# Two transformer blocks on one core: another order of the turns on four engines, with lags up to seven

## The chip, the cores and the metric

The kernel runs on one core of a Trainium2 chip. The metric is the device time of one execution in microseconds (us). Several executions of the kernel before were timed, and one more was profiled. The engines named in the text are TensorE (PE; its weight loads are PEld), VectorE (DVE), ScalarE (ACT), GpSimd (POOL) and SyncE (SP), whose queue issues nearly all DMAs.

## The reference, cut to what matters

32 sequences of 32 rows with 144 features pass through two blocks in float32. Each block has the same frame; the modulation comes from a condition vector `c` of each sequence.

```
sh1, sc1, g1, sh2, sc2, g2 = split(silu(c) @ Wa + ba, 6)
x = x + g1 * attn(ln(x) * (1 + sc1) + sh1)
x = x + g2 * mlp (ln(x) * (1 + sc2) + sh2)
```

Block 0: causal attention within a sequence, 16 heads of 9 features, keys over the 32 rows; MLP 144 to 576 to 144 with silu. Block 1: the attention is over the 16 heads of one row (a 16 x 16 table per row), and its MLP has an exact gelu.

## The kernel before, in words

The 1024 rows are 8 tiles of 128 rows; X holds all of them in SBUF, rows on the partitions. Each tile goes through some 60 steps on four engines. The four layer norms are numbered 0 to 3: before attention 0, MLP 0, attention 1, MLP 1. For norm i the steps are `statistics` (L588) and `variance` (L592) on DVE, `inverse_root` on POOL (L358, L360), `centre` (L601) and `modulate` (L610) on DVE, `transpose_norm` on PE (L892) and `copy_norm` on ACT (L433). Then:

- attention 0: `values` (L906) and `queries_keys` (L922) on PE; `spread_values`, `copy_queries`, `spread_keys` on ACT; `causal_scores` on PE (L939), `causal_max` and `causal_shift` on DVE (L629, L633), `exp_causal` on ACT, `transpose_probs` on PE (L950), `copy_probs` on ACT, `weigh_values` on PE (L961), `causal_sum_inverse` and `causal_context` on DVE, `transpose_context` on PE, `copy_context` on ACT, `project0` on PE (L977), `gate` 0 (L617) and `residual` 0 (L623) on DVE;
- MLP 0: `hidden` 0 on PE (L994), `tanh_hidden` on ACT, `silu_hidden` on DVE (L650), `mlp_out` 0 on PE (L1007), `gate` 1 and `residual` 1 on DVE;
- attention 1: `qkv1` on PE (L1016), `copy_qkv` on ACT; products of queries and keys (L236, pieces 0 to 2 on POOL, piece 3 on DVE), their sums (`sum_scores`, L670), `heads_max`, `heads_shift` on DVE, `exp_heads` on ACT, products with the values (L244, the same split), `sum_values` (L696), `heads_context`, two 32 x 32 block transposes (L707, L712) on DVE, `project1` on PE (L1029), `gate` 2 and `residual` 2 on DVE;
- MLP 1: `hidden` 1 (L994), `gelu_hidden` (L495), `mlp_out` 1 (L1007), `gate` 3, `residual` 3, and the tile's output DMA.

Nothing plans at run time. Each engine runs its own `turn(i, have)`, a list of steps written out by hand; `have(lag)` says that tile i - lag exists, and the step is issued for it. `pipeline` repeats the turn for i = 0 to TILES + MAX_LAG - 1, fully unrolled. So in one turn every engine works on several tiles at different steps. An engine issues strictly in its list's order; between engines there are only semaphores that count tiles. Most tiles of data are single buffers (`qT`, `Kx`, `p0`, `pT`, `xm`, `th`, `pq`, `pa`), and each PSUM bank serves several steps: `bank_a` norm 0 and queries/keys; `bank_b` norm 1, hidden 0, probabilities, context; `bank_c` hidden 0's last piece, weighed values, project 0; `bank_e` norm 2, qkv, MLP 0's output, hidden 1's last piece; `bank_f` norm 3, hidden 1, project 1, MLP 1's output; `bank_s` values and scores; `bank_d` the centred rows and the sums of attention 1. That a bank may be written again follows in part from an explicit wait, in part from the order of the lists.

At the start PE computes the modulation of tiles 0 and 1 at once (`direct`, L866) and then of all tiles (`modulation`, L877); `modulation` on ACT copies it (L419), and SP writes it to DRAM and reads it back replicated (`keep`, L250, `replicate`, L258).

Of the kernel before, what the change touches and what calls it, by code (L numbers as in the profile page):

```python
# [15 lines left out]
TILES = NSEQ * SEQ // P  # L16
# [16 lines left out]
MAX_LAG = 6  # L33
# [4 lines left out]
WARMUP = 8  # L38

# [63 lines left out]
def build(nc, src, out):  # L103
    ctx = ExitStack()
    with ctx:
# [154 lines left out]

        def first(t):

            return t == 0
# [63 lines left out]
        def _(pool):  # L327
# [48 lines left out]
            def turn(i, have):  # L376

                if have(5):
                    t = i - 5
                    value_products(t, 1)  # L380
                if have(1):
                    t = i - 1
                    inverse_root(t, 0)
                if i == 0:
                    rest_of_setup()
                if have(3):
                    t = i - 3
                    inverse_root(t, 1)
                if have(5):
                    t = i - 5  # L390
                    value_products(t, 2)
                if have(4):
                    t = i - 4
                    score_products(t, 0)
                    score_products(t, 1)
                    score_products(t, 2)
# [6 lines left out]
                if have(5):  # L403
                    t = i - 5
                    inverse_root(t, 3)
# [3 lines left out]
        def _(act):  # L409
# [56 lines left out]
            def exp_causal(t):  # L466
                act.wait_ge(S["dve_s"], t + 1)
# [30 lines left out]
            def turn(i, have):  # L498

                if have(2):  # L500
                    t = i - 2
                    exp_causal(t)
                if have(1):
                    t = i - 1
                    spread_values(t)
                    copy_queries(t)
                if have(2):
                    t = i - 2
                    copy_probs(t)
                if have(1):  # L510
                    t = i - 1
                    spread_keys(t)
                if i == 1:
                    copy_direct(1)
                    modulation(0)
# [3 lines left out]
                if have(2):  # L519
                    t = i - 2  # L520
                    copy_context(t)
                if have(3):
# [8 lines left out]
                if i == 1:  # L531
                    modulation(1)
# [9 lines left out]
                if have(2):  # L542
                    t = i - 2
                    tanh_hidden(t)
            pipeline(act, turn)

        @block.vector
        def _(dve):
# [82 lines left out]
            def causal_shift(t):  # L631
                dve.wait_ge(S["dve_mx"], t + 1)
# [14 lines left out]
            def silu_hidden(t):  # L647

                dve.wait_ge(S["act_th"], t + 1)
# [14 lines left out]
            def sum_scores(t, piece):  # L664
                hs = slice(piece * HG, (piece + 1) * HG)
                if piece < HG - 1:
                    dve.wait_ge(S["pool_pq"], t * POOL_PIECES + (piece + 1) * HG // HP)
# [8 lines left out]
            def heads_shift(t):  # L676
                dve.wait_ge(S["dve_mx1"], t + 1)
# [12 lines left out]
            def sum_values(t, piece):  # L690
                hs = slice(piece * HG, (piece + 1) * HG)
                if piece < HG - 1:
                    dve.wait_ge(S["pool_pa"], t * POOL_PIECES + (piece + 1) * HG // HP)
# [15 lines left out]
            def features_to_rows(t):  # L709

                dve.wait_ge(S["dve_y1"], t + 1)
# [3 lines left out]
            def turn(i, have):  # L715

                if have(0):
                    t = i
                    statistics(t, 0)
                if have(5):  # L720
                    t = i - 5
                    statistics(t, 3)
                    variance(t, 3)
                if have(0):
                    t = i
                    variance(t, 0)
                if have(4):
                    t = i - 4
                    heads_sum(t)
# [3 lines left out]
                if have(0):  # L733
                    t = i
                    centre(t, 0)
                if have(2):
                    t = i - 2
                    gate(t, 0)
                    residual(t, 0)
                if have(5):  # L740
                    t = i - 5
                    modulate(t, 3)
                if have(2):
                    t = i - 2
                    statistics(t, 1)
                if have(4):
                    t = i - 4
                    heads_sum_inverse(t)
                    sum_values(t, 0)
                if have(2):  # L750
                    t = i - 2
                    variance(t, 1)
                if have(4):
                    t = i - 4
                    value_products(t, 3)
                    sum_values(t, 1)
                if have(2):
                    t = i - 2
                    centre(t, 1)
                if have(0):  # L760
                    t = i
                    modulate(t, 0)
                if i == 0:
                    clear_values(1)
                    nc.vector.memset(rest1[:], 0.0).then_inc(S["zeros1"], 1)
                if have(2):
                    t = i - 2
                    modulate(t, 1)
                if have(4):
                    t = i - 4  # L770
                    sum_values(t, 3)
                    sum_values(t, 2)
# [344 lines left out]
```

## Time and profile before

| what | us |
|---|---|
| median of 3 runs | 217.42 (217.34 to 218.3) |
| the profiled execution | 217.01 |
| its span, first to last instruction | 215.2 |
| PE busy in the span | 167.2 |
| DVE busy | 150.7 |
| POOL busy | 107.5 |
| ACT busy | 86.7 |

The profile is one execution. Busy time is the time in which an engine had an instruction under way; the mean granted clock of PE over the span was 0.905 of full speed. The span leaves out what the execution spends before the first and behind the last instruction, 1.8 us here.

### The profile page before, as it was taken

The numbers are of one execution on the slowest core, as the hardware profiler recorded it, in microseconds if no ns is written. First come the engines' busy times: TensorE is split into PE (matmuls) and PEld (weight loads), VectorE is DVE, ScalarE is ACT, GpSimd is POOL, SyncE is SP. The second block draws the span as 40 slices with busy tenths as digits, with TensorE's granted clock in tenths as the row PEclk, the third lists the DMA queues.
The fourth block names the chain that finished last, engine by engine and source line by source line (L and its number), as shares of the span: only waits on it lengthen the run. The fifth ranks groups of instructions, "written<-read, shape, count | busy, mean of one in ns | idle before, by whom it ended". The sixth has DMA issues, their size and how long they took to land.

```text
span 215.2 us, 5485 instructions
## 1 busy us (share of the span) xinstructions
PE 167.2 (78%) x2176; PEld 126.7 (59%) x2176; DVE 150.7 (70%) x398; ACT 86.7 (40%) x195; POOL 107.5 (50%) x183
## 2 busy tenths in 40 slices
PE   7598679699697898969796978796779577438383
PEld 2355458559446766956694668566557445427272
DVE  7612361478699898869977997799699859675401
ACT  2265513524524625841773197237125304421001
POOL 5110110146497299249905990796479369581100
PEclk9799857979969999999999999999999958957859
DMA  6932559999800000000000000000000000000000
GB/s 170 246 137 63 146 189 233 282 235 230 172 2 3 3 0 3 2 17 0 3 3 14 3 0 3 15 3 2 16 1 2 0 17 0 2 13 3 14 0 14
DMA packets 8477, 12.15 MB, mean 56 GB/s; under 512 B 1539, under 2 KB 7171, under 8 KB 8451
## 3 DMA queue, kind: packets, MB, share of 16 engines
q1 hardware_dynamic: 8196, 11.73, 21.4%
q8 instruction: 17, 0.28, 0.6%
q14 instruction: 10, 0.07, 0.1%
q10 hardware_dynamic: 254, 0.07, 0.1%
HBM read 10.98 MB, written 0.81 MB: 55 GB/s over the span
## 4 chain that ended last, share of the span: by engine, by line
PE 44%; DVE 26%; POOL 17%; issue 7%; ACT 3%; POOLq 0%; ACTq 0%; DVEq 0%
POOL pa L244 8%; PE bank_a L922 7%; PE bank_f L1029 5%; PE bank_e L1007 5%; POOL rstd L360 5%; DVE pq L236 3%; PE bank_f L994 3%; DVE X L623 3%; PE bank_f L1007 3%; PE bank_s L906 3%; PE bank_b L994 3%; DVE bank_d L696 3%; PE bank_e L1016 3%; DVE st L588 2%; POOL ve L358 2%
## 5 line engine op out<-in xcount | busy, mean ns | idle before, releaser
L358 POOL TENSOR_TENSOR ve<-mv,epst 128x1 f32<-128x1 f32 x32 | 7.6, 239 | 89.1 <-DVE mv L592 88.9
L236 POOL TENSOR_TENSOR pq<-QKV 128x288 f32<-128x288 f32 x48 | 39.0, 845 | 1.2 <-ACT QKV L486 1.2
L244 POOL TENSOR_TENSOR pa<-P,QKV 128x288 f32<-128x288 f32 x48 | 38.3, 820 | 2.6 <-ACT P L490 2.6
L696 DVE TENSOR_REDUCE bank_d<-pa 128x36 f32<-128x576 f32 x32 | 23.5, 741 | 2.2 <-POOL pa L244 2.0
L670 DVE TENSOR_REDUCE s<-pq 128x64 f32<-128x576 f32 x32 | 23.4, 730 | 1.1 <-POOL pq L236 1.0
L360 POOL TENSOR_TENSOR rstd<-ve,mhalf 128x1 f32<-128x1 f32 x32 | 20.5, 640 | 2.5
L1029 PE MATMUL bank_f<-wp,y 32*32 32x144 f32 (+1 forms) x320 | 12.2, 296 | 10.9 <-DVE X L623 10.9
L617 DVE TENSOR_TENSOR bank_f<-bank_f,MOD 128x144 f32<-128x144 f32 x16 | 5.0, 314 | 20.9 <-PE bank_f L1007 10.7
L994 PE MATMUL bank_f<-xmT,w1m 128*128 128x128 f32 x64 | 15.1, 324 | 3.1 <-ACT QKV L486 1.8
L1029 PEld LDWEIGHTS bank_f<-wp,y 32*32 32x32 f32 (+1 forms) x320 | 9.5, 109 | 12.2 <-DVE X L623 12.0
L601 DVE SCALAR_TENSOR_TENSOR bank_d<-X,mv,MOD 128x144 f32<-128x144 f32 x32 | 11.8, 376 | 6.3 <-ACT MOD L425 5.7
L994 PE MATMUL bank_b<-xmT,w1m 128*128 128x128 f32 x64 | 14.2, 306 | 2.4 <-ACT xmT L433 2.2
L994 PEld LDWEIGHTS bank_f<-xmT,w1m 128*128 128x128 f32 x64 | 11.5, 225 | 5.3 <-ACT QKV L486 3.0
L610 DVE SCALAR_TENSOR_TENSOR xm<-bank_d,rstd,MOD 128x144 f32<-128x144 f32 x32 | 11.6, 364 | 4.3 <-POOL rstd L360 3.8
L994 PE MATMUL bank_f<-xmT,rest 128*128 128x128 f32 x64 | 14.1, 307 | 0.0
L433 ACT ACTIVATE xmT<-bank_f 128x256 f32<-128x256 f32 x8 | 3.1, 384 | 26.6 <-PE bank_f L892 26.6
L1007 PE MATMUL bank_f<-w,hT 128*128 128x144 f32 (+1 forms) x80 | 11.6, 292 | 2.5 <-ACT hT L496 2.5
L994 PE MATMUL bank_b<-xmT,rest 128*128 128x128 f32 x64 | 13.4, 293 | 0.0
L922 PE MATMUL bank_a<-xmT,attn 128*100 128x128 f32 x64 | 13.3, 291 | 0.0
L994 PEld LDWEIGHTS bank_b<-xmT,w1m 128*128 128x128 f32 x64 | 10.6, 208 | 4.4 <-ACT xmT L433 3.9
L460 ACT ACTIVATE Kx<-bank_a,kmask 100x256 f32<-100x256 f32 x32 | 12.5, 480 | 0.0
L922 PE MATMUL bank_a<-xmT,rest 128*100 128x128 f32 x64 | 12.5, 277 | 0.0
(130 smaller groups left out, 402.5 us busy)
## 6 DMA issues: line engine op xcount, KB each, us to landing
MOD<-kept SPq DMA_DIRECT2D x16, 216.0 KB, 5.9
MOD<-kept SPq DMA_DIRECT2D x16, 108.0 KB, 3.4
MOD<-kept SPq DMA_DIRECT2D x24, 54.0 KB, 3.5
wa<-in_wa SPq DMA_DIRECT2D x4, 270.0 KB, 5.4
w<-in_dn SPq DMA_DIRECT2D x2, 360.0 KB, 6.7
w1m<-in_up SPq DMA_DIRECT2D x2, 288.0 KB, 6.0
out<-X SPq DMA_DIRECT2D x8, 72.0 KB, 1.6
X<-in_x SPq DMA_DIRECT2D x1, 432.0 KB, 6.7
```

Of the source, the lines that this page charges most:

```text
L236: return engine.tensor_tensor(pq[:, hs], q.unsqueeze(2).broadcast_to([P, n, H, HD]), k.unsqueeze(1).broadcast_to([P, n, H, HD]), ALU.mult)
L244: return engine.tensor_tensor(pa[:, hs], p.unsqueeze(2).broadcast_to([P, n, HD, H]), v.unsqueeze(1).broadcast_to([P, n, HD, H]), ALU.mult)
L358: nc.gpsimd.tensor_tensor(ve[i][:], mv[i][:, 1:2], epst[:], ALU.add).then_inc(S[f"pool_ve{i}"], 1)
L360: nc.gpsimd.tensor_tensor(rstd[i][:], ve[i][:], mhalf[:], ALU.pow).then_inc(S[f"rstd{i}"], 1)
L460: last = nc.scalar.activation(Kx[:, :, :, h, :].rearrange("p j b k -> p (j b) k"), bank_a[0:HI + GW, 2 * P:4 * P].rearrange("p (a k) -> p ...
L601: nc.vector.scalar_tensor_tensor(u[i], tile(X, t), mv[i][:, 0:1], mod(t, 3 * i + 1), ALU.subtract, ALU.mult).then_inc(S[f"cen{i}"], 1)
L670: nc.vector.tensor_reduce(s1[:, hs], pq[:, hs], axis=AX.X, op=ALU.add).then_inc(S["dve_s1"], 1)
L696: nc.vector.tensor_reduce(o1[:, hs], pa[:, hs], axis=AX.X, op=ALU.add).then_inc(S["dve_o1"], 1)
L922: last = mm(bank_a[0:HI + GW, col:col + P], wqk[k][:, which, j, :], xmT[0][:, k, :], start=k == 0, stop=k == KC - 1)
L994: last = mm(dst, w1[i][k][:, m * P:m * P + cols], xmT[xi][:, k, :], start=k == 0, stop=k == KC - 1)
L1007: last = mm(dst, hT[i][0:r, m, :], w2[i][0:r, m, :], start=m == 0, stop=m == MC - 1)
L1029: last = mm(bank_f[32 * s:32 * s + 32, 0:D], y2[32 * s:32 * s + rows, j, 0:SEQ], wp1[32 * s:32 * s + rows, j, :], start=j == 0, stop=j == 4)
```

## The change

The steps stay the same, and so do their operands. What changes is their order in the four lists, the lags that go with it, and waits that make the new order safe. The number of turns goes from 14 to 15, as `MAX_LAG` is 7. Where turns are cut is a matter of numbering: counted on a common ring, PE's list of before, from `transpose_norm` 1 on (lags in brackets), was

```
before: xT1(3) xT0(1) up0(3) v(1) qk(1) dn1(6) pT(2) dn0(3) av(2) pr1(5) cxT(2) xT2(3) pr0(2) qkv(3) xT3(5) s(1) up1(5)
after:  xT1(3) xT0(1) up1(6) up0(3) qk(1) pr1(5) pT(2) dn0(3) av(2) dn1(6) cxT(2) v(1) pr0(2) xT2(3) xT3(5) s(1) qkv(3)
```

where xT is `transpose_norm`, up `hidden`, dn `mlp_out`, v `values`, qk `queries_keys`, s `causal_scores`, pT `transpose_probs`, av `weigh_values`, cxT `transpose_context`, pr `project`, qkv `qkv1`. In the same numbering ACT's ring changes only by `spread_values`, which moves from ahead of `copy_queries` to behind `copy_context`. POOL's ring of before was ir0, ir1, values 2, scores 0, 1, 2, ir2, values 0, ir3, values 1 (ir is `inverse_root`, the others the products by piece); after it is ir0, ir1, values 2, values 1, scores 1, scores 0, scores 2, ir3, ir2, values 0. DVE's ring is reordered throughout; the new list stands in the diff.

```diff
-MAX_LAG = 6
+MAX_LAG = 7
+POOL_SCORES, POOL_VALUES = (1, 0, 2), (0, 2, 1)
+SCORES, VALUES = (3, 1, 0, 2), (3, 0, 2, 1)
+        def freed(engine, signal, tiles):
+            if tiles > 0:
+                engine.wait_ge(S[signal], min(tiles, TILES))
 (POOL, score_products and value_products)
-                    pool.wait_ge(S["dve_s1"], t * HG)
+                    pool.wait_ge(S["dve_s1"], (t - 1) * HG + SCORES.index(piece) + 1)
-                    pool.wait_ge(S["dve_o1"], t * HG)
+                    pool.wait_ge(S["dve_o1"], (t - 1) * HG + VALUES.index(piece) + 1)
 (waits for the release of a buffer or bank)
+ exp_causal:          freed(act, "pe_pT", t)
+ causal_shift:        freed(dve, "act_p", t)
+ silu_hidden:         freed(dve, "pe_dn0", t)
+ heads_shift:         freed(dve, "act_p1", t)
+ features_to_rows:    freed(dve, "pe_pr1", t)
+ transpose_norm 0:    freed(pe, "act_q", t); freed(pe, "act_k", t)
+ transpose_norm 3:    freed(pe, "dve_x3", t)      (was act_h1)
+ weigh_values:        freed(pe, "dve_h", t)
+ mlp_out 0:           freed(pe, "act_h1", t - 2)
+ mlp_out 1:           freed(pe, "dve_x2", t + 2)
+ project1:            freed(pe, "act_h1", t)      (was dve_x3)
 (DVE's new turn, each with its lag)
+ centre2(4) gate3(7) modulate3(6) modulate2(4) residual3(7) value_products3(5) gate0(3) variance0(1)
+ residual0(3) heads_sum(5) statistics1(3) heads_sum_inverse(5) variance1(3) sum_values3(5) centre1(3)
+ centre0(1) modulate1(3) modulate0(1) sum_values0(5) causal_max(2) sum_values2(5) score_products3(4)
+ sum_values1(5) sum_scores3(4) heads_context(5) sum_scores1(4) heads_to_rows(5) causal_shift(2)
+ features_to_rows(5) sum_scores0(4) silu_hidden(3) sum_scores2(4) statistics0(0) gate2(5) heads_max(4)
+ residual2(5) heads_shift(4) statistics3(5) gate1(3) variance3(5) residual1(3) causal_sum_inverse(2)
+ statistics2(3) causal_context(2) variance2(3) centre3(5)
```

At the start, `queries_keys(0)` now comes ahead of `direct(1)` and `modulation(0)`, and `values(0)` behind them; ACT copies the second modulation only behind `copy_probs(0)`.

## Rows read from the trace of the kernel before

**Rows 1.** The page's 40 slices: the clock granted to PE, in tenths.

```profile
PEclk9799857979969999999999999999999958957859
```

**Rows 2.** Windows from gate 1 to gate 1: length, busy time and count by engine, clock, DMA.

```profile
39.82:55.20 15.38, 13.21 (x207) 10.32 (x210) 10.91 (x29) 6.72 (x20) 7.16 (x12) 0.89 1.07 243
55.20:72.50 17.30, 13.83 (x206) 9.80 (x208) 15.85 (x39) 7.25 (x21) 11.95 (x18) 0.90 0.17 36
72.50:92.04 19.54, 17.52 (x278) 14.10 (x281) 17.18 (x46) 10.84 (x26) 13.10 (x20) 1.00 0.01 2
92.04:112.78 20.74, 17.61 (x279) 14.11 (x283) 17.38 (x48) 10.85 (x26) 13.17 (x20) 1.00 0.02 6
112.78:133.52 20.74, 17.60 (x279) 14.10 (x281) 17.39 (x47) 10.84 (x26) 13.16 (x20) 1.00 0.02 5
133.52:152.36 18.84, 14.91 (x197) 11.58 (x199) 16.66 (x43) 8.49 (x17) 12.33 (x18) 1.00 0.02 6
152.36:169.76 17.40, 13.55 (x148) 10.57 (x147) 15.53 (x42) 6.44 (x12) 12.32 (x18) 1.00 0.02 6
169.76:188.83 19.07, 11.99 (x118) 8.16 (x118) 13.97 (x33) 5.34 (x9) 12.72 (x18) 0.82 0.03 9
188.83:201.51 12.68, 7.65 (x72) 6.44 (x72) 7.84 (x18) 2.42 (x4) 4.69 (x7) 0.73 0.03 7
201.51:215.20 13.69, 6.69 (x32) 5.67 (x32) 2.49 (x8) 1.14 (x3) 0.74 (x2) 0.75 0.02 5
```

**Rows 3.** The chain that ended last, one full turn: start, us, what.

```profile
107.15 0.77 PE bank_s L906 x56
...
109.84 1.23 PE bank_f L1007 x10
...
112.78 0.33 DVE bank_e L617
114.66 1.47 PE bank_f L1029 x40
...
117.94 0.70 POOL rstd L360
...
120.38 1.10 POOL rstd L360
...
122.39 1.54 POOL pa L244 x2
...
123.96 0.76 DVE bank_d L696
124.72 1.26 DVE pq L236
```

**Rows 4.** Timeline of PE in that turn; in brackets the idle time before and its releaser.

```profile
107.15 0.27 PE L906 MATMUL bank_s<-attn,xmT 128*32 128x36 f32 x8 [0.96 <-DVE s L633]
...
114.66 1.43 PE L1029 MATMUL bank_f<-wp,y 32*32 32x144 f32 x40 [1.50 <-DVE X L623]
```

**Rows 5.** The chain, the last tile from gate 2 to gate 3.

```profile
201.51 0.33 DVE bank_f L617
...
203.72 0.38 DVE xm L610
...
212.37 0.33 DVE bank_f L617
```

**Rows 6.** The chain: block 0 of the first tiles, and one product late.

```profile
26.77 0.33 DVE bank_c L617
...
30.66 3.76 PE bank_b L994 x16
...
48.23 2.05 PE bank_b L994 x16
...
175.63 3.25 PE bank_e L1016 x4
```

**Rows 7.** Timeline of SP's queue: the second write of the modulation.

```profile
26.15 0.45 SPq L250 DMA_DIRECT2D kept<-mods  x1
```

More of the change, by code:

```diff
@@ L521, in turn @@
                     copy_context(t)
+                if have(1):
+                    t = i - 1
+                    spread_values(t)
                 if have(3):
@@ L715, in turn @@
             def turn(i, have):
+                if have(4):
+                    t = i - 4
+                    centre(t, 2)
+                if have(7):
+                    t = i - 7
+                    gate(t, 3)
+                if have(6):
+                    t = i - 6
+                    modulate(t, 3)
+                if have(4):
+                    t = i - 4
+                    modulate(t, 2)
+                if have(7):
+                    t = i - 7
+                    residual(t, 3)
@@ new lines, in turn @@
+                if have(5):
+                    t = i - 5
+                    value_products(t, 3)
+                if have(3):
+                    t = i - 3
+                    gate(t, 0)
+                if have(1):
+                    t = i - 1
+                    variance(t, 0)
+                if have(3):
+                    t = i - 3
+                    residual(t, 0)
+                if have(5):
+                    t = i - 5
+                    heads_sum(t)
+                if have(3):
+                    t = i - 3
+                    statistics(t, 1)
@@ new lines, in turn @@
+                if have(5):
+                    t = i - 5
+                    heads_sum_inverse(t)
+                if have(3):
+                    t = i - 3
+                    variance(t, 1)
+                if have(5):
+                    t = i - 5
+                    sum_values(t, 3)
+                if have(3):
+                    t = i - 3
+                    centre(t, 1)
+                if have(1):
+                    t = i - 1
+                    centre(t, 0)
+                if have(3):
+                    t = i - 3
+                    modulate(t, 1)
@@ L732, in turn @@
                     centre(t, 3)
[L733 to L765, printed above, removed]
@@ L884, in transpose_norm @@
                 ps = (bank_a, bank_b, bank_e, bank_f)[i]
-                if i in (0, 3) and not first(t):
-                    pe.wait_ge(S["act_k" if i == 0 else "act_h1"], t)
+                if i == 0:
+                    freed(pe, "act_q", t)
+                    freed(pe, "act_k", t)
+                if i == 3:
+                    freed(pe, "dve_x3", t)
                 if first(t):
@@ L945, in transpose_probs @@
             def transpose_probs(t):
-                if not first(t):
-                    pe.wait_ge(S["dve_h"], t)
+                freed(pe, "dve_h", t)
                 pe.wait_ge(S["act_p"], t + 1)
@@ L1092, in turn @@
                     hidden(t, 1)
+                if have(2):
+                    t = i - 2
+                    hidden(t, 0)
+                if have(0):
+                    t = i
+                    queries_keys(t)
+                if i == 0:
+                    direct(1)
+                    modulation(0)
+                if have(4):
+                    t = i - 4
+                    project1(t)
+                if have(1):
+                    t = i - 1
+                    transpose_probs(t)
+                if have(2):
+                    t = i - 2
+                    mlp_out(t, 0)
+                if have(1):
+                    t = i - 1
+                    weigh_values(t)
+                if have(5):
+                    t = i - 5
+                    mlp_out(t, 1)
+                if have(1):
+                    t = i - 1
+                    transpose_context(t)
             pipeline(pe, turn)
```

316 lines of the change are left out of this document (144 added, 172 removed).

## The prediction

> **What bounds the kernel now.** I read the page first, then the chain of waits in order of time, then windows of the span, then the timelines of the four engines. PE is the busiest engine, 167.2 of 215.2 us, and DVE has 150.7, so neither fills the span. The clock row [rows 1] shows 0.9 and more from about 60 us to 190 us and lower figures at both ends.
>
> The windows are cut at the start of gate 1 of each tile, a marker that exists in both orders (the gates start at 39.82, 55.20, 72.50, 92.04, 112.78, 133.52, 152.36 and 169.76 us), then at gate 2 of tiles 6 and 7 (188.83, 201.51) and at the end [rows 2]. In the two full turns, 20.74 us each, PE is busy for 17.6 us and DVE for 17.4 us: each stands idle for more than 3 us, and POOL for 7.6. So the turn is set by a ring of waits through all engines and not by an engine. The chain shows it [rows 3]: `values` (107.15) waits for the previous tile's shift; behind it on PE come queries/keys, MLP 1's output (109.84), the probabilities' transpose and MLP 0's output, which ends in gate 1 (112.78); the residual of MLP 1 lets `project1` start (114.66); its gate and statistics lead to POOL's `rstd` (117.94); two pairs of value products (the second at 122.39) and two more roots (one at 120.38) follow in POOL's order; then DVE sums (123.96), multiplies piece 3 (124.72) and shifts, and `values` starts again 20.74 us later. Of this ring much is order, not data.
>
> **The change part by part.** Nothing is computed more or less, so I take busy times of engines from [rows 2] and ask which waits the new lists leave.
>
> *PE's ring.* Every item keeps its duration; only waits can go. (a) `values` moves behind the context's transpose, where its 0.77 us [rows 3] cover ACT's copy of the context; the shift that it waits for has long ended. (b) MLP 1's output, 1.23 us, stood ahead of the probabilities' transpose and MLP 0's output; now it fills PE's wait for DVE's context. (c) `project1`, 1.47 us, no longer waits for residual 3: its bank is free when gelu has read it, and DVE's second transpose is done earlier in its turn. The gaps in front of `values` and `project1`, 0.96 and 1.50 us [rows 4], were most of PE's 3.1 us of idle time in a full turn, and these go. (d) Hidden 1 and hidden 0 stand back to back and cover gelu and tanh. What stays is a small wait for scores behind `spread_values` and for the copy of qkv in front of hidden 1: 0.1 to 0.6 us by the durations around them.
>
> *POOL and DVE.* POOL's values 1 no longer stand between ir3 and ir0, so a pair of them, 1.54 us [rows 3], leaves the ring. POOL has 13.2 us of work in a turn and slack of 5. DVE's work is 17.4 us. By placing one after the other I find it waiting once for `rstd` of norm 2 (from gate to modulate is 2.2 us, [rows 5], 201.51 to 203.72, and only some 1.1 us of other work lie behind the variance) and once for MLP 0's output: 0.3 to 0.7 us in all.
>
> *The ring of data that stays:* gate 1, modulate 2 (2.2 us), its transpose (0.5), the other transpose, scores and qkv (some 3.4), copy (0.6), hidden 1 and 0 (each 2.05 us for its 16 products into the large bank [rows 6] and 0.6 for the rest), tanh and silu (1.8), MLP 0's output (1.4), gate 1 again: 15.2 us. It is shorter than the work of PE. So a full turn is PE's 17.6 us and 0.5 us of waits: 18.1, from 20.74. The bounds are 17.6 (PE never waits) and 20.7 (another ring takes the old one's place); I take the value near the lower, because PE and DVE both have the work to fill it.
>
> *The added waits.* Most name an event of an engine that was over long before in this order: `act_q`/`act_k` at transpose 0, `act_p1`, `pe_pr1`, `pe_pT`, `act_p`, `dve_h`. Two are close. Transpose 3 waits for residual 3, which DVE issues right behind modulate 3 and 2: 0 to 0.3 us; behind it on PE stand scores and qkv. MLP 1's output waits for residual 2 of a later tile, ended about 1 us before. Together I take 0, with 0 to 0.5 us a turn.
>
> *The first turns.* `values(0)` goes behind `direct(1)` and `modulation(0)` and its spreading on ACT no longer runs beside queries/keys; scores of tile 0 come about 1.4 us later. The copy of the second modulation on ACT falls in front of the copy of the context: 0.5 us. `values(1)` now stands ahead of `project0(0)`, 0.7 to 1.2 us. Gate 0 of tile 0 comes 1.1 us later than 26.77 [rows 6]. In the next turn hidden 0 is followed by queries/keys without `values`, which gives 0.7 back: gate 1 of tile 0 at 40.2 us, from 39.82. Bounds: 39.5 and 42. The late copy of the modulation costs SP nothing: the DMA that waits for it left at 26.15 us [rows 7], and the copy will end near 24.
>
> *The filling turns.* Second marker interval: 13.9 from 15.38 (project 0 ahead of qkv, so norm 1 starts 0.9 earlier; `values` off the path, 0.7). Third: 16.6 from 17.30. Fourth: 17.1 from 19.54, PE's 17.5 less what is not there yet, both rings as above.
>
> *The draining turns.* Without norm 0 and queries/keys: 17.0 from 18.84 (DVE's 16.66 and waits). Without block 0's attention: 15.5 from 17.40 (DVE's 15.53). From gate 1 of tile 7 to gate 2 of tile 6: before 19.07 us, as gate 2 of tile 5 (waiting for a `project1` held by residual 3) stood ahead of modulate 2, then qkv at low clock (3.25 us, [rows 6]), POOL's products, sums, and another residual 3 ahead of `project1`. After: modulate 2 starts 2.4 us behind the gate, the transpose and copy end at 4.0, qkv at 7.3 with the same low clock, its copy at 7.9; POOL has just finished the values of tile 6; DVE needs piece 3, the last sums, context and both transposes until 12.3; `project1` until 13.8; gate 2 at 14.0. So 14.0 from 19.07. From gate 2 of tile 6 to that of tile 7: `project1(7)` no longer waits for MLP 1's output and residual 3 of tile 6: 11.0 from 12.68. The rest has the same steps [rows 5], and transpose 3 waits 0.2 for residual 3 of tile 6: 13.9 from 13.69.
>
> **The sum.** 40.2 + 13.9 + 16.6 + 17.1 + 18.1 + 18.1 + 17.0 + 15.5 + 14.0 + 11.0 + 13.9 = 195.4 us of span, against 215.2. With the 1.8 us around the span the profiled execution would take 197.2, from 217.01; the median lies 0.4 above that execution. I add 0.4 for short waits that placing leaves out: 198.0 us.
>
> **A rule weighed.** In the chain one `rstd` took 1.10 us where another took 0.70 [rows 3]; DVE had its value products of piece 3 under way. The Trainium skill, SBUF — State Buffer, section "Who interferes with whom", says that a VectorE instruction with two SBUF inputs and a GpSimd instruction that reads SBUF block each other for the whole instruction. The trace agrees with that here. Taken as a bound by that page, each root or centre that now meets a product of the other engine could wait for one whole product, 0.8 us, three times a turn. That would make a full turn up to 20 us and the whole some 210 us.
>
> **The rivals.**
> - *Full gain as placed*, 198 us, own range 194.5 to 202. For it: idle PE and DVE time with work beside it. Chance 0.6.
> - *The ring closes elsewhere.* Roots wait behind products on POOL, modulate 2 and 1 come late, and hidden 0 and silu with them: turns of 19.5, half of the gain in filling and draining too. That saves half of the 20 us: 207, range 202 to 214. For it: [rows 3] show two roots stretched beside DVE's products, and the order puts ir0 and ir1 behind values 0. Against: POOL's 5 us of slack. Chance 0.25. The blocking above is one way into it, and its 0.4 (1.10 less 0.70) three times in each of 8 turns would make about 10 us.
> - *Better than placed*: the drain at full clock (qkv 1.8 instead of 3.25, hidden 1 2.6 instead of 4.8 per late tile), 191 to 194.5. Against: [rows 1] low there. Chance 0.09.
> - *No change*: the ring has another member of 20.7 us, most likely scores behind `spread_values`. Chance 0.03.
> - *Slower*: PE falls to the lower clock in the full turns. Hidden 0 took 3.76 us at the low and 2.05 at the high level [rows 6]. The ring of data holds 9.9 us of PE's work, which would be some 18; the turn would be 23.3, and six turns would bring about 225 us. It decides once the granted clock in the windows of 92 to 133 us [rows 2] falls below some 0.75. Against: it is 1.00 there, and the change takes idle time from PE. Chance 0.03.
>
> **How the numbers follow.** Differences over 0.5% are what a measurement of this kernel can tell from none. Faster has 0.6 + 0.25 + 0.09, rounded to 0.94; no change 0.03; slower 0.03. The range from 193.5 to 208 holds the first case and the greater part of the second, and leaves out its far end and the best of the third.
>
> **What would show it.** In the full turns PE busy 17.6 of about 18.1 us, no idle time in front of `values` or `project1`, DVE's idle time under 1 us. Gate 1 of tile 0 near 40, of tile 7 near 156; gate 2 of tile 6 near 170, of tile 7 near 181. If full turns are over 19, the second case holds, and the wait that then ends last on DVE (`rstd` or MLP 0's output) tells which. If the turns are right and the time is not, the drain was mis-sized.

## The result and the profile after

The changed kernel took 201.48 us (median of 4 runs, 201.27 to 203.5) where the kernel before, in the same comparison, took 217.86 (217.34 to 221.79): a ratio of 0.928, with an interval of 0.920 to 0.936. The prediction said 198.0 us, 193.5 to 208; the time lies in that range, 3.5 us above the forecast. Of every kernel some executions are slower, at a lower granted clock; a median is over all of them, a ratio with its interval over the faster ones alone, so the two need not agree. The profiled execution took 201.28 us, with a span of 199.5 against 215.2, so the two spans can be compared piece by piece.

The page of the kernel after, first the clock row of its 40 slices, then busy time, share and instructions of each engine:

```profile
PEclk9979587899999999999999999999999975998569
...
PE 164.5 (82%) x2176; PEld 126.9 (64%) x2176; DVE 146.5 (73%) x398; ACT 85.7 (43%) x195; POOL 106.6 (53%) x183
```

No engine has more work than before. The low clock still stands at both ends, as in [rows 1]. The windows of the kernel after are cut at the same markers as [rows 2], from gate 1 of tile 0 on, with the same columns:

```profile
41.54:55.61 14.07, 11.98 (x207) 9.38 (x208) 11.07 (x29) 6.72 (x20) 7.15 (x12) 1.00 1.07 234
55.61:72.33 16.72, 13.77 (x256) 10.54 (x259) 16.07 (x42) 7.23 (x21) 12.21 (x18) 1.00 0.28 60
72.33:89.83 17.50, 16.25 (x269) 12.81 (x261) 16.69 (x47) 10.68 (x26) 13.00 (x20) 1.00 0.01 2
89.83:107.50 17.67, 17.34 (x279) 14.21 (x281) 16.92 (x47) 10.62 (x26) 12.98 (x20) 1.00 0.02 6
107.50:125.17 17.67, 17.35 (x279) 14.21 (x281) 16.72 (x46) 10.62 (x26) 13.01 (x20) 1.00 0.02 6
125.17:142.48 17.31, 15.23 (x261) 12.31 (x264) 16.25 (x44) 9.73 (x22) 12.11 (x18) 1.00 0.02 7
142.48:158.46 15.98, 13.48 (x151) 10.96 (x150) 15.35 (x42) 6.14 (x12) 12.11 (x18) 1.00 0.03 7
158.46:172.24 13.78, 10.39 (x77) 7.30 (x75) 11.40 (x28) 4.80 (x8) 11.37 (x16) 0.75 0.02 6
172.24:184.40 12.16, 6.53 (x72) 5.27 (x72) 8.20 (x21) 2.84 (x5) 5.77 (x8) 0.95 0.03 7
184.40:199.50 15.10, 9.09 (x42) 7.83 (x42) 2.91 (x10) 1.14 (x3) 0.74 (x2) 0.71 0.03 10
```

Set against [rows 2], from first to last: the stretch up to gate 1 of tile 0 is 1.72 us longer; then come -1.31, -0.58 and -2.04 in the filling turns, -3.07 twice in the full turns, -1.53 and -1.42 as the pipeline drains, -5.29 and -0.52 up to gate 2 of tiles 6 and 7, and +1.41 in the last stretch. Together that is -15.7 us, the whole difference of the spans.

A full turn is 17.67 us, of which PE is busy for 17.34. The ring of [rows 3] is gone; the chain of the kernel after runs through almost nothing but PE:

```profile
107.89 1.42 PE bank_f L1041 x10
109.53 0.72 PE bank_s L936 x58
110.94 0.30 ACT Vx L453
...
112.57 1.66 PE bank_e L1050 x4
114.26 0.54 ACT QKV L495
114.84 2.05 PE bank_f L1024 x16
...
117.47 1.98 PE bank_b L1024 x16
...
120.04 1.92 PE bank_a L952 x16
121.96 1.36 PE bank_f L1062 x40
```

MLP 1's output (L1041) and `values` (L936) are followed by scores, qkv, hidden 1 and 0, queries/keys and `project1` (L1062). POOL and DVE do not appear. The one idle stretch of PE above 0.2 us in this turn is in its timeline, second line here; the other two belong to the start and the end (idle time and its releaser in brackets):

```profile
17.83 0.37 PE L964 MATMUL bank_s<-causalb,selb 32*128 32x256 bf16 x2 [1.39 <-ACT Vx L453]
111.59 0.39 PE L964 MATMUL bank_s<-causalb,selb 32*128 32x256 bf16 x2 [0.23 <-ACT Vx L453]
182.35 2.00 PE L1062 MATMUL bank_f<-wp,y 32*32 32x144 f32 x40 [3.22 <-DVE y L728]
```

The waits of 0.96 and 1.50 us of [rows 4] are gone.

### The profile page after: what moved, and what is told of

The parts are those of the page before. It is cut to its first block, busy times and chain, and to the rows that moved or that the text cites. A ratio compares the mean times of both kernels' runs of the same rounds, so it can differ in the third digit from the quotient of the medians.

```text
span 199.5 us, 5532 instructions
## 1 busy us (share of the span) xinstructions
PE 164.5 (82%) x2176; PEld 126.9 (64%) x2176; DVE 146.5 (73%) x398; ACT 85.7 (43%) x195; POOL 106.6 (53%) x183
## 4 chain that ended last, share of the span: by engine, by line
PE 56%; DVE 20%; POOL 8%; ACT 8%; issue 6%; DVEq 0%; ACTq 0%; POOLq 0%
PE bank_f L1024 8%; PE bank_a L952 7%; PE bank_b L1024 5%; PE bank_e L1050 5%; PE bank_f L1041 4%; PE bank_f L1062 4%; PE bank_e L1041 4%; POOL pa L246 3%; ACT Vx L453 3%; DVE bank_d L711 2%; PE bank_s L936 2%; POOL rstd L367 2%; PE bank_b L979 2%; PE bank_e L1024 2%; PE bank_f L886 2%
## 5 line engine op out<-in xcount | busy, mean ns | idle before, releaser
L365 POOL TENSOR_TENSOR ve<-mv,epst 128x1 f32<-128x1 f32 x32 | 6.3, 196 | 74.9 <-DVE mv L604 74.5
L246 POOL TENSOR_TENSOR pa<-P,QKV 128x288 f32<-128x288 f32 x48 | 41.4, 889 | 0.0
L367 POOL TENSOR_TENSOR rstd<-ve,mhalf 128x1 f32<-128x1 f32 x32 | 17.6, 551 | 2.5
L1062 PE MATMUL bank_f<-wp,y 32*32 32x144 f32 (+1 forms) x320 | 12.0, 292 | 7.2 <-DVE y L728 6.4
L952 PE MATMUL bank_a<-xmT,attn 128*100 128x128 f32 x64 | 14.8, 319 | 1.0 <-ACT xmT L441 1.0
L1041 PE MATMUL bank_f<-w,hT 128*128 128x144 f32 (+1 forms) x80 | 13.2, 317 | 2.7 <-DVE X L635 1.7
L613 DVE SCALAR_TENSOR_TENSOR bank_d<-X,mv,MOD 128x144 f32<-128x144 f32 x32 | 10.7, 367 | 6.3 <-ACT MOD L433 5.7
L1062 PEld LDWEIGHTS bank_f<-wp,y 32*32 32x32 f32 (+1 forms) x320 | 9.5, 107 | 8.7 <-issue 7.2
L952 PE MATMUL bank_a<-xmT,rest 128*100 128x128 f32 x64 | 14.0, 305 | 0.0
L1041 PEld LDWEIGHTS bank_f<-w,hT 128*128 128x128 f32 (+1 forms) x80 | 11.4, 207 | 4.0 <-DVE X L635 2.5
L622 DVE SCALAR_TENSOR_TENSOR xm<-bank_d,rstd,MOD 128x144 f32<-128x144 f32 x32 | 10.7, 362 | 2.1 <-POOL rstd L367 1.6
L490 ACT ACTIVATE th<-bank_b 128x512 f32<-128x512 f32 x8 | 4.8, 597 | 17.2 <-PE bank_c L1024 17.2
```

The lines of the kernel that those rows point to most:

```text
L246: return engine.tensor_tensor(pa[:, hs], p.unsqueeze(2).broadcast_to([P, n, HD, H]), v.unsqueeze(1).broadcast_to([P, n, HD, H]), ALU.mult)
L367: nc.gpsimd.tensor_tensor(rstd[i][:], ve[i][:], mhalf[:], ALU.pow).then_inc(S[f"rstd{i}"], 1)
L613: nc.vector.scalar_tensor_tensor(u[i], tile(X, t), mv[i][:, 0:1], mod(t, 3 * i + 1), ALU.subtract, ALU.mult).then_inc(S[f"cen{i}"], 1)
L622: nc.vector.scalar_tensor_tensor(xm[i][:, 0:D], u[i], rstd[i][:], mod(t, 3 * i), ALU.mult, ALU.add).then_inc(S[f"xm{i}"], 1)
L952: last = mm(bank_a[0:HI + GW, col:col + P], wqk[k][:, which, j, :], xmT[0][:, k, :], start=k == 0, stop=k == KC - 1)
L1041: last = mm(dst, hT[i][0:r, m, :], w2[i][0:r, m, :], start=m == 0, stop=m == MC - 1)
```

## The theory and its rivals

*Theory.* The turn fell because every order-made link of the ring went at once, until PE's own work set the turn. Then each link put back alone must cost about a microsecond of every full turn, and each taken out alone of the kernel before must give little, as the next one closes the ring. The miss against 198 lies at the two ends, where PE waits and its granted clock falls.

*Rivals.* One of the moves does it all (the shift that `values` waited for is the candidate); the finer waits on POOL do it; or the ends are late for waits alone, with the clock a bystander.

## The full turn: one link put back, or taken out

**`values` early again.** In the kernel after, PE issues `values` ahead of `queries_keys` for the same tile:

```diff
-                if have(1):
-                    t = i - 1
-                    values(t)
 ...
                 if have(0):
                     t = i
+                    values(t)
                     queries_keys(t)
```

> The kernel after, with values back ahead of queries/keys on PE. Theory (each PE step belongs where PE would wait): the 0.7 us of values now stand on the way from hidden 0 to MLP 0's output, and nothing covers ACT's copy of the context; full turn 18.3 to 18.5 us from 17.67, whole 205 to 208 us. Rival (PE's ring is set by PE's total work, the place does not matter): full turn 17.7, whole within 0.5% of 201.5.

Measured: 211.83 us (208.22 to 216.34), ratio 0.964 [0.957, 0.970]; the full turn is 18.79 us (gate 1 at 95.49, 114.28 and 133.07). Both lie above what was expected, 205 to 208 and 18.3 to 18.5. PE's timeline of this kernel shows the wait of [rows 4] again, and one for the context's copy, which `values` no longer covers:

```profile
108.37 0.27 PE L936 MATMUL bank_s<-attn,xmT 128*32 128x36 f32 x8 [0.71 <-DVE s L646]
...
116.78 0.51 PE L1007 MATMUL bank_c<-wp0m,ctxT 128*128 128x144 f32 x2 [0.47 <-ACT ctxT L485]
```

Together 1.18 us, and the turn is longer by 1.12. Of the whole's excess, the end of this execution has a part: its last stretch, from gate 2 of tile 7 on, takes 16.98 us at a clock of 0.50. This link costs about a third of the turn's 3.07 us, not all of it.

**MLP 1's output early again.**

```diff
                     project1(t)
+                if have(5):
+                    t = i - 5
+                    mlp_out(t, 1)
 ...
                     weigh_values(t)
-                if have(5):
-                    t = i - 5
-                    mlp_out(t, 1)
```

> The kernel after, with MLP 1's output back ahead of the probabilities' transpose on PE, so between project 1 and the transpose. Theory: it holds MLP 0's output back by its own 1.2 us and by its wait for residual 2 (about 1 us, same bank), so gate 1 and the context come 2.2 us later: full turn 19.5 to 20, whole 212 to 216 us. Rival (PE's total work sets the turn): under 18.3 and under 205.

Measured: 217.98 us (209.68 to 221.02), a full turn of 19.66 (92.59, 112.25, 131.91). The turn came as expected. The whole tells little: its four executions spread by 11 us around the expected 212 to 216. The one at 209.68 had a mean clock of 0.95 over its span, the profiled one, at 217.45, of 0.88, and of 0.60 in its last 44 us. PE's timeline:

```profile
109.05 1.49 PE L1041 MATMUL bank_f<-w,hT 128*128 128x144 f32 x10 [0.97 <-DVE X L635]
...
113.52 0.44 PE L999 MATMUL bank_b<-ident,ctx 128*128 128x128 f32 x2 [0.88 <-DVE ctx L657]
```

MLP 1's output waits for a residual on DVE, and the transpose of the context for DVE's context: the gap that this product had filled. Together 1.85 of the 1.99 us that the turn grew.

**POOL's values 1 back between the roots.** `value_products(t, 1)` right behind `value_products(t, 0)`:

```diff
-POOL_SCORES, POOL_VALUES = (1, 0, 2), (0, 2, 1)
+POOL_SCORES, POOL_VALUES = (1, 0, 2), (0, 1, 2)
 ...
                     value_products(t, 0)
+                    value_products(t, 1)
 ...
                     value_products(t, 2)
-                    value_products(t, 1)
```

> The kernel after, with POOL's value products 1 back behind value products 0 and so ahead of the roots of norms 0 and 1. Theory: these roots come 1.5 us later, DVE waits for them before modulate 1, transposes 1 and 0 on PE come 1 to 1.5 us later and hold hidden 1 behind them: full turn 18.5 to 19.2, whole 206 to 211. Rival (POOL's slack of 4 us covers it, hidden 1 needs only the copy of qkv): full turn under 17.9, whole within 1% of 201.5.

Measured: 209.51 us (205.55 to 211.64), ratio 0.954 [0.938, 0.969]; full turns of 18.75 and 19.03 (92.75, 111.50, 130.53), both as expected. In the chain of this kernel, in the second of these turns:

```profile
113.71 3.55 POOL pa L246 x4
```

PE's timeline, 2 us behind:

```profile
119.42 0.44 PE L923 MATMUL bank_b<-ident,xm 128*128 128x128 f32 x2 [1.19 <-DVE xm L622]
```

POOL is back on the chain with four products in a row, and PE waits 1.19 us for a normed tile whose root stood behind them.

**One link out of the kernel before.** `values` moved behind the transpose of the context on PE, and `spread_values` behind `copy_context` on ACT; nothing else of the change:

```diff
 (ACT)
-                    spread_values(t)
                     copy_queries(t)
 ...
                     copy_context(t)
+                if have(1):
+                    t = i - 1
+                    spread_values(t)
 (PE)
-                    values(t)
                     queries_keys(t)
 ...
                     transpose_context(t)
+                if have(1):
+                    t = i - 1
+                    values(t)
```

> The kernel before, with one part of the change alone: values moves behind the context's transpose on PE, spread_values behind copy_context on ACT. Theory (the wait of values for the shift was a link of the ring of 20.74 us): queries/keys no longer wait behind it, gate 1 comes about 1.6 us earlier in a turn: full turn 19.1, whole 206 to 210 us. Rival (the ring closes through another link, project 1 behind residual 3 or the gelu's table load): full turn 20.3 or more, whole 214 us or more.

Measured: 219.75 us (215.74 to 223.09), ratio 1.003 [0.993, 1.012]; the full turns are 19.94 and 19.93. The theory had said 19.1 and 206 to 210 us, the rival 20.3 or more; the turn fits neither. PE's timeline:

```profile
113.00 1.43 PE L1031 MATMUL bank_f<-wp,y 32*32 32x144 f32 x40 [1.49 <-DVE X L625]
...
117.25 0.99 PE L1018 MATMUL bank_e<-wqkvm,xmT 128*128 128x432 f32 x2 [0.90 <-ACT xmT L433]
```

The wait of `values` is gone, but the spreading now stood in front of the copy of norm 2 on ACT, and qkv waited for that. The next kernel moves it one place further:

```diff
-                if have(1):
-                    t = i - 1
-                    spread_values(t)
 ...
                     copy_norm(t, 2)
+                if have(1):
+                    t = i - 1
+                    spread_values(t)
```

> The kernel before with values behind the context's transpose on PE, as in the last such run, but spread_values on ACT behind copy_norm 2 instead of behind copy_context. Theory (in the last such run the 1.2 us of spread_values stood ahead of the copy that qkv waits for, 0.90 us of idle PE a turn): full turn 19.0 from 19.93. Rival (the idle time moves to the scores, which now wait for the spreading): full turn 19.6 to 19.9. The whole depends on the clock of the last stretch: 214 to 217 us.

Measured: 217.06 us (215.07 to 217.93) beside 220.02 for the kernel before, ratio 1.002 [0.987, 1.017]; full turns 19.73 and 19.72. The 19.0 of the theory missed again. The turn lies in the rival's range, but not by its cause: PE does not wait for the scores; it waits 1.49 us for the residual ahead of `project1` and 0.49 for silu ahead of the probabilities' transpose. The chain tells what closes the ring now:

```profile
112.52 1.47 PE bank_f L1031 x40
...
115.80 0.70 POOL rstd L360
116.50 1.51 POOL pa L244 x2
...
120.24 1.55 POOL pa L244 x2
...
122.57 1.26 DVE pq L236
...
128.43 0.66 PE bank_b L952 x4
```

It is the rest of [rows 3]: a residual lets `project1` start, then root, value products, sums, piece 3 and silu. Only 1.0 us lay below the link that was removed. It is not seen in the whole: in this execution gate 1 of tile 7 comes at 166.69 us, 3.07 ahead of the kernel before, but from there to the end it takes 49.5 us instead of 45.4, at clocks of 0.74, 0.50 and 0.71 in the three stretches where [rows 2] have 0.82, 0.73 and 0.75.

**Finer waits on POOL.** The kernel after, its two waits by whole tiles:

```diff
-                    pool.wait_ge(S["dve_s1"], (t - 1) * HG + SCORES.index(piece) + 1)
+                    pool.wait_ge(S["dve_s1"], t * HG)
 ...
-                    pool.wait_ge(S["dve_o1"], (t - 1) * HG + VALUES.index(piece) + 1)
+                    pool.wait_ge(S["dve_o1"], t * HG)
```

> The kernel after, with POOL's old waits for all four sums of the tile before instead of one piece. Theory (the order gives the gain, not finer waits): all sums are done when POOL gets there, whole within 0.3% of 201.5. Rival (the finer waits let POOL start early and are part of the gain): full turn 18.2 or more, whole 204 or more.

Measured: 203.29 us (201.84 to 205.17), ratio 0.931 [0.926, 0.937], and full turns of 17.67 and 17.68, the same as the kernel after. The median is above the expected 200.9 to 202.1, but the lateness of the profiled execution comes mostly ahead of these waits: gate 1 of tile 0 is at 44.03 us, 2.5 later, before POOL has begun its first product. From there to gate 3 of tile 7 it takes 156.5 us, the kernel after 155.1 and, in another execution shown below, 156.7. So the finer waits give nothing in the turn, and nothing that can be told from the ends' own spread.

The three links put back alone cost 1.1, 2.0 and 1.1 to 1.4 us of a turn. None of them is the 3.07 us, and the finer waits are not either, so both rivals of a single cause fell. Their sum, 4.2 to 4.5 us, is more than 3.07: the costs overlap. The other half of the theory, that a link taken out alone gives little, was tried with `values` only. It gave 0.8 and, with the spreading in a better place, 1.0 us of a turn, nearly what the same link costs when it is put back. What the other links would give alone is not shown.

## The two ends

At the start of the kernel after, tile 0's scores wait 1.39 us for `spread_values` (the timeline above), and `modulation(1)` follows. The chain of the kernel after, at its start:

```profile
18.80 2.59 PE bank_e L905 x8
...
22.48 3.72 PE bank_a L952 x16
...
30.41 0.32 DVE bank_c L629
...
34.31 2.97 PE bank_b L1024 x16
...
41.54 0.33 DVE bank_e L629
```

`modulation(1)` takes 2.59 us and tile 1's queries/keys 3.72 us, where the same 16 products take 1.92 in the full turn. Gate 0 of tile 0 starts at 30.41 instead of the 26.77 of [rows 6].

**`modulation(1)` ahead of the scores.**

```diff
+                if i == 1:
+                    modulation(1)
                 if have(1):
                     t = i - 1
                     causal_scores(t)
-                if i == 1:
-                    modulation(1)
```

> The kernel after, with the second modulation product ahead of the scores of tile 0 on PE, where PE waits 1.39 us for spread_values. Theory (the late start is order, plus a clock that fell in that wait): the scores come at most 0.7 us later, transpose 0 of tile 1 about 1.5 to 2.5 us earlier, queries/keys of tile 1 run at the high level (1.9 instead of 3.7 us); gate 1 of tile 0 at 38 to 40 us instead of 41.5, whole 198.5 to 200.5. Rival (the chain shift, exp, transpose of the probabilities sets it, or the DMA): gate 1 of tile 0 within 0.5 us of 41.5, whole 201 to 202.

Measured: 200.51 us (196.43 to 203.52). Its chain:

```profile
16.18 1.55 PE bank_e L905 x8
19.50 1.99 PE bank_a L952 x16
...
29.33 3.58 PE bank_b L1024 x16
...
37.17 0.33 DVE bank_e L629
```

The modulation fills PE's wait, both it and queries/keys take about what they take at the full clock, and gate 1 of tile 0 starts at 37.17, 4.4 us ahead of the kernel after and below the expected 38 to 40. The median gained only 1 us and stands at the upper end of what was expected; its executions differ by 7 us. In the profiled one, at 200.42, gate 2 of tile 6 came 4.8 us earlier (167.46), but gate 3 of tile 7 only 0.9 (195.74 against 196.63). The drain took 28.3 us instead of 24.4, at a clock of 0.50 from gate 2 of tile 6 to the end. The execution of 196.43 had a mean clock of 0.94, the profiled one 0.90.

**The drain reordered.** MLP 1's output of tile 6 ahead of `project1` of tile 7 on PE, and gate and residual 3 of tile 6 behind DVE's last transpose:

```diff
 (DVE, in the last turns)
-                    gate(t, 3)
+                    if t != TILES - 2:
+                        gate(t, 3)
 ... (residual 3 in the same way)
                     features_to_rows(t)
+                    if t == TILES - 1:
+                        gate(t - 1, 3)
+                        residual(t - 1, 3)
 (PE)
-                    freed(pe, "dve_x2", t + 2)
+                    freed(pe, "dve_x2", t + 2 if t < TILES - 2 else t + 1)
 ...
+                if t == TILES - 1:
+                    freed(pe, "dve_x3", t)
 ...
+                    if t == TILES - 1:
+                        mlp_out(t - 1, 1)
                     project1(t)
 ...
-                    mlp_out(t, 1)
+                    if t != TILES - 2:
+                        mlp_out(t, 1)
```

> The kernel after, with MLP 1's output of tile 6 ahead of project 1 of tile 7 on PE, its gate and residual behind the last block transpose on DVE. Theory (in the last turn the tail waits for gate 3 and residual 3 of tile 6, which share the bank): from gate 2 of tile 7 to the end 13.7 instead of 15.1 us, gate 2 itself 0.3 later; whole 200 to 200.7. Rival (the way from gate 2 through statistics and root is as long anyway): no change.

Measured: 201.87 us (200.7 to 207.5), ratio 0.922 [0.917, 0.927]; 200 to 200.7 had been expected. The wait that this was to take away is in DVE's timeline of the kernel after:

```profile
187.91 0.32 DVE L629 TENSOR_TENSOR bank_f<-bank_f,MOD 128x144 f32<-128x144 f32 x1 [1.81 <-PE bank_f L1041]
188.14 0.36 DVE L622 SCALAR_TENSOR_TENSOR xm<-bank_d,rstd,MOD 128x144 f32<-128x144 f32 x1
```

Gate 3 of tile 6 (first line) waits for PE while the modulation of tile 7 (second line), whose input is there, stands behind it. In the reordered kernel that modulation starts 2.20 us behind gate 2 instead of 3.74. From gate 2 of tile 7 to the end it takes 13.58 us, as expected (13.7). But its gate 2 comes at 188.62 us, 4.2 later and not 0.3, with hidden 1 of tile 6 and `project1` at the low clock. The clock differs between the two executions, so what the reordering is worth by itself stays open.

**Both.**

> Both edits, at the start and in the last turn. Theory: the gains add up, 197.5 to 199.8 us. Rival: what the start gains is lost again in the first turns, 200 to 201.5.

Measured: 198.21 us (197.93 to 202.22), ratio 0.909 [0.905, 0.914]; gate 1 of tile 0 at 38.11. The time is as expected, but that the two gains add up is not shown by it: the execution of 196.43 us, with the modulation alone, was faster than all four of these.

**PE kept busy in the drain.** If the clock is the cause at the end, products that nothing reads must make the end shorter, although they add work. This kernel has `modulation(1)` first, the drain in the order of the kernel after, and 30 products of zeros into a bank that is free by then, at the places where PE would wait: 3 before transpose 2 of tile 7, 2 and 8 before `project1` of tiles 6 and 7, 2 each before transpose 3 and hidden 1 of both tiles, and 3 each before MLP 1's output of tiles 5 to 7. A wait for the last causal shift stands ahead of the first three, so that their bank is free.

```diff
+            def fill(n, bank):
+                for _ in range(n):
+                    mm(bank, warm[:, 0:P], warm[:], start=True, stop=True)
 ...
                     t = i - 4
+                    if t in (6,):
+                        fill(2, bank_s[:, 0, :])
+                    if t == 7:
+                        fill(8, bank_s[:, 0, :])
                     project1(t)
```

> The kernel after with the second modulation product ahead of the scores of tile 0, and with idle PE time of the last turns filled by 30 products of zeros into a free bank (their result is not used). Theory (the last stretch is long because the granted clock falls while PE waits): hidden 1 of tile 7 takes 2.1 us for its 16 large products instead of 3.6 to 3.8, MLP 1's outputs 1.5 instead of 2.8, from gate 2 of tile 6 to gate 3 of tile 7 20.5 to 22 us instead of 24.4 to 28.3; whole 194 to 196.5. Rival (the fill does not hold the clock, or stands in the way): whole 197 or more.

Measured: 193.44 us (192.84 to 194.8), ratio 0.895 [0.884, 0.906], a little below the expected 194 to 196.5. The full turn stays at 17.67. From gate 2 of tile 6 to gate 3 of tile 7 it takes 20.75 us; the kernel after took 24.39 and, in another execution shown below, 26.88; the kernel with `modulation(1)` first and no such products 28.28. Hidden 1 of tile 7 in its chain:

```profile
185.09 2.02 PE bank_f L1024 x16
```

And the window from gate 2 of tile 7 to the end:

```profile
180.99:193.00 12.01, 8.22 (x51) 5.64 (x50) 2.91 (x10) 1.14 (x3) 0.74 (x2) 1.00 0.04 12
```

The last stretch is 12.01 us at a clock of 1.00, against 15.10 at 0.71, and hidden 1 of tile 7 takes 2.02 us for its 16 products, where it took 3.75 in the kernel with `modulation(1)` first alone. The products cost nothing that can be seen, as they stand in waits. The wait of the modulation of tile 7 behind gate 3 of tile 6 shrinks too, with the order unchanged: it starts 2.47 us behind gate 2 instead of 3.74, as MLP 1's output ahead of it takes 1.51 us instead of 2.78.

**PE kept busy at the start too.** The same with 11 more such products around tile 0's attention, in `bank_f`:

```diff
                     t = i - 2
+                    if t == 0:
+                        fill(4, bank_f[:])
                     transpose_norm(t, 1)
 ... (2 before causal_scores(1), weigh_values(0) and transpose_context(0), 1 before project0(0))
```

> As m_tail_filled, and 11 more such products between the steps of tile 0's attention. Theory: hidden 0 of tile 0 takes 2.1 instead of 3.5 us for its 16 large products; gate 1 of tile 0 1.5 us earlier than with the tail alone (about 35.6 instead of 37.2 us); whole 192.5 to 195. Rival (the next turns wait for something else, a weight or POOL): gain at gate 1 of tile 0 gone by tile 2, whole as m_tail_filled.

Measured: 193.54 us (191.15 to 194.18), ratio 0.891 [0.873, 0.909]. Its profiled execution, with a span of 189.4 us, has the shorter piece from gate 0 to gate 1 of tile 0, 9.92 us against 11.43, and hidden 0 at the full clock:

```profile
26.24 0.32 DVE bank_c L629
29.88 2.02 PE bank_b L1024 x16
...
36.16 0.33 DVE bank_e L629
```

But the medians of the two filled kernels cannot be told apart, so for the whole this stays unsettled. In the eight executions of the two filled kernels the mean clock is 0.970 to 0.991; in the kernel after, in eight executions, it is 0.892 to 0.923.

**The kernel after once more, in the same comparison as the filled ones.**

> The kernel after, unchanged, on the same chip as the three others. Every theory expects its full turns at 17.67 us and 201 to 203.5 us; what differs from its first profile shows how much the clock at the start and the end moves by itself.

Measured: 202.98 us (201.61 to 203.97), ratio 0.938 [0.924, 0.951]. The intervals of the filled kernels lie wholly below it. In this execution, 2.5 us longer than the first by its span, the full turns are 17.68 and 17.67; gate 1 of tile 0 is 0.95 later, which is made up by gate 2 of tile 6 (172.27), and gate 3 of tile 7 comes at 199.15. Its last window:

```profile
185.07:202.00 16.93, 10.95 (x42) 9.28 (x42) 2.90 (x10) 1.13 (x3) 0.74 (x2) 0.52 0.03 9
```

The same 42 instructions of PE, in the same order, take 10.95 us of busy time at a clock of 0.52 and 9.09 at 0.71, and the stretch 16.93 instead of 15.10. With the 12.80 us before it, against 12.16, that makes the 2.5 us. One piece earlier it was the other way: 12.77 us at a clock of 1.00, against 13.78 at 0.75.

## Why the prediction came out as it did

- *The idle times in front of `values` and `project1`* (steps a and c) and *MLP 1's output in PE's wait* (b): these went as said. Put back alone, (a) costs 1.1 us of a turn and (b) 2.0.
- *POOL's values 1 out of the ring*: 1.1 to 1.4 us of a turn, somewhat less than the 1.54 us of one pair. The slack that the prediction gave POOL is there: 13.0 us of work in 17.67.
- *The full turn*, 18.1 forecast, 17.67 measured. PE's busy time was forecast at 17.6 and came to 17.34; of the 0.5 us of waits only 0.23 came, for scores behind `spread_values`, one of the two places named. The copy of qkv was in time there. DVE's idle time was forecast under 1 us: it is 0.75 and 0.95. In the second turn 0.4 of it is for MLP 0's output, as named; the other wait, 0.6, is for `project1` and not for `rstd` of norm 2.
- *The filling and draining turns*: 14.07, 16.72, 17.50, 17.31 and 15.98 against 13.9, 16.6, 17.1, 17.0 and 15.5. All five are late, by 0.1 to 0.5, 1.5 us together; the two full turns gave 0.9 back. In the turn from 125.17 PE has no queries/keys left to cover ACT: it waits 0.66 us for y and 0.79 for the probabilities, whose exponential comes behind a table load of 1.28 us on ACT at 138.51. The prediction counted no such wait.
- *The first turns*: this term failed. Forecast 40.2, within bounds of 39.5 to 42; measured 41.54. In sum the waits were counted about right, though the forecast of 1.1 us at gate 0 is less than the delays named for it (1.4, 0.5 and 0.7 to 1.2) and does not say which overlap. But `modulation(1)` and tile 1's queries/keys were left at their old 1.60 and 1.92 us, and took 2.59 and 3.72. Part of that came back in hidden 0, 2.97 us instead of the 3.76 of [rows 6]. The move of one block removed 4.4 us.
- *The drain, first piece*: 13.78 against 14.0, but by another path, so the number is in part luck. The forecast let DVE's second transpose end 12.3 us behind the gate at 158.46 and hold `project1`. It ended after 11.0 (at 169.43), and `project1` waited on for gelu, behind hidden 1 of tile 5 at the low clock (3.78 us):

```profile
170.74 1.43 PE L1062 MATMUL bank_f<-wp,y 32*32 32x144 f32 x40 [0.84 <-ACT hT L505]
```

In the other execution of the kernel after, at a clock of 1.00, `project1` does wait for the transpose, which ends after 11.1 us there, and the piece takes 12.77.
- *The drain, second and third piece*: 12.16 and 15.10 against 11.0 and 13.9, failed by 1.2 us each. `project1(7)` waits 3.22 us for y on an idle PE and then takes 2.00 instead of the 1.43 of a full turn. Gate 3 of tile 6 holds modulate 3 of tile 7 for 1.5 us, a stop that the prediction looked for on PE (0.2 us for transpose 3) and not on DVE, and hidden 1 of tile 7 takes 3.59. The filled kernels separate clock and waits in part: at clocks of 0.94 and 1.00 the second piece still takes 11.61 and 11.58, so about 0.6 of its miss is waits, and the third 12.01 and 12.05.
- Together the pieces miss by 1.34 + 0.17 + 0.12 + 0.40 - 0.43 - 0.43 + 0.31 + 0.48 - 0.22 + 1.16 + 1.20 = 4.10 us, which is 199.5 less 195.4. The start and the last two pieces are 3.70 of it. The forecast of the whole missed by less, 3.5, as 0.4 us had been added for short waits and the median lies 0.2 above the profiled execution and not 0.4. The clock row was misread at one place: in [rows 1] the 9s end near 172 us and not 190. And the slow rival's 225 us is low: six turns of 5.2 us more, on 198, are 229.
- *The rivals.* The ring did not close elsewhere. The rival's own mark, a turn over 19 us, is missing. Some stretching of POOL's work is seen, but in another place, and what causes it is not shown: POOL's roots fell to a mean of 0.55 us and its value products rose to 0.89, as these lines show, against 0.64 and 0.82 in the kernel before (operations of POOL by shape; count, then busy us and mean ns):

```profile
L246 POOL TENSOR_TENSOR pa<-P,QKV 128x288 f32<-128x288 f32 x48 | 41.4, 889 | 0.0
...
L367 POOL TENSOR_TENSOR rstd<-ve,mhalf 128x1 f32<-128x1 f32 x32 | 17.6, 551 | 2.5
```

The 0.8 us three times a turn that this bound would have made is not there: POOL's products in the new order stretch by 0.07 us each, within its slack. The rival of the low clock in the full turns did not come (1.00 there). The better rival, a drain at full clock in 191 to 194.5, has its time in the filled kernels, 193.4 and 193.5, but a part of that is their start: gate 1 of tile 0 is at 38.77 and 36.16 instead of 41.54. In the change itself the clock stayed low, as [rows 1] had it.

Open is how much the filling pieces and the start owe to waits alone. And the wait of `project1` for residual 3 was not undone alone: with the new order of DVE it would wait for something that DVE issues only later.

## What to carry over

Where every engine stands idle and the chain passes through all of them, place the whole turn anew and price it by the busiest engine's work plus its few real waits; the one link that was taken out alone gave 0.8 to 1.0 of the 3.07 us (19.9 and 19.7 us a turn of 20.7), since the next ring lies 1 us below, and nothing in the whole. Price the first and last turns apart, with each product at the clock that the stretch will have: a move that lets PE wait there costs its wait and the slower work behind it. In these stretches other due work, or products that nothing reads, put into PE's waits gave 8 to 9.5 us of the whole together, 193.4 from 201.5 or, beside it, 203.0.

## What the runs showed that was not expected

The same kernel differs by 2.5 us of span between two executions with identical full turns. The last two pieces make 2.47 of it, and the differences ahead of them cancel. In these two pieces the granted clock was 0.60 and 0.52 in one and 0.95 and 0.71 in the other. PE had waited there again and again: in the kernel after 0.97, 0.89 and 3.22 us ahead of `project1(7)`, and 0.76 and 0.89 behind it. With products of zeros in the waits the clock was 0.94 and 1.00 in the same two pieces, and 16 products of hidden 1 took 2.02 us instead of 3.59 to 3.75. Of 1.2 and 2.4 GHz, the two levels, the lower one nearly doubles such a product.

The Trainium skill, TensorE: Matmul & The Clock Gate, section "Loop structure matters more than you think", says that whether matmuls stay at the full clock is decided by the loop nest, by whether they follow each other without long waits. The runs here agree: the same last two tiles take 20.75 us with the waits filled and 24.39 to 28.28 in the three executions without them that are told of here.
